# Expert table with rows of x1, mean and scale; the residual added by the experts; set-up loads in rows of 2 KB

## The diff under test

1. The table's rows hold x1 itself, then node, first choice, lead, mean and 1/deviation: 261 numbers instead of 259. Routing doesn't normalise; its logits are formed from x1 with centred router weights, and scaled afterwards. Routing doesn't store x1.
2. The experts normalise their rows, and the expert that is a row's first choice adds x1. The output is filled with zeros during the edge phase, 25 stores.
3. Rows in routing have eight slots instead of four (two for x1 and four for z before); the wait ahead of a send is for the same send of the pair before.
4. Routing and experts are two blocks of the program. The rows of a block of experts have four slots and are loaded two blocks ahead. The scatter of an expert block waits for the block before only where the expert changes, and otherwise for the one before that.
5. Set-up: edge lists are loaded in rows of 512 numbers (2 KB) instead of 128; the second copy of the source list (`wide`) is made on chip; three vectors are loaded as rows and turned; the clears wait for the weights.

```diff
-        raw = {k: sb(f"raw_{k}", [P, ETILES, P], dt) for k, dt in ...}
+        raw = {k: sb(f"raw_{k}", [P, LTILES, LONG], dt) for k, dt in ...}
...
-            tiles, long_row = BFULL // SPAN, BATCH * P
-            for half in (0, SPAN):
-                act.dma_start(wide[half:half + SPAN, 0:tiles, :], ...
...
-            act.wait_ge(s_clear, 6)
+            act.wait_ge(s_clear, 5)
+            act.wait_ge(s_w, WEIGHTS)
+            act.nop(nofuse=True)
             for acc, n in clears[:READY]:
                 act.dma_start(clear_rows(acc, n), zeros).then_inc(s_zeroed, 16)
...
+            for to, bits in ((wide[0:SPAN], (P - 1) * P), (wide[SPAN:P], P - 1)):
+                nc.vector.tensor_scalar(to[:, 0:BTILES:2, :], upper, bits, None, ALU.bitwise_and).then_inc(s_masked, 1)
...
+            def blank_out(n):
...
+                    act.dma_start(out[bass.ds(n * BLANK * P, BLANK * P), :].rearrange("(p a) d -> p (a d)", a=BLANK),
+                                  blank).then_inc(s_blankout, 16)
...
 # routing, SyncE
-                sp.dma_start(pair_of(out, i), x1[:, u % 2]).then_inc(s_x1st[u % 2], 16)
...
 # routing, GpSimd
-                    if not below(i, 2):
-                        pool.wait_ge(s_sent[u % 2][c][m], 16 * turns_before(i, u))
+                        if not below(i, 1):
+                            pool.wait_ge(s_sent[c][m], 16 * i)
...
 # routing, VectorE
-            for c in range(2):
-                last = nc.vector.tensor_scalar(z[:, u, c, 0:D], x1[:, s, c, :], mv[:, s, c, 0:1], scl[:, s, c:c + 1],
-                                               ALU.subtract, ALU.mult)
-            last.then_inc(s_z, 1)
...
-            nc.vector.tensor_tensor(lg[:], logit, br[:].rearrange("p (a e) -> p a e", a=1).to_broadcast([P, 2, NE]),
-                                    ALU.add).then_inc(s_lg, 1)
+                for c in range(2):
+                    last = nc.vector.scalar_tensor_tensor(out=lg[:, c, :], in0=logit[:, c, :], scalar=row[:, u, c, RSTD:RSTD + 1],
+                                                          in1=brc[:], op0=ALU.mult, op1=ALU.add)
...
 # experts, VectorE
+                for c in range(2):
+                    last = nc.vector.tensor_scalar(zn[:, s, c, :], row[:, u, c, 0:D], row[:, u, c, MEAN:MEAN + 1],
+                                                   row[:, u, c, RSTD:RSTD + 1], ALU.subtract, ALU.mult)
...
+                    last = nc.vector.tensor_scalar(xe[:, s, c, :], row[:, u, c, 0:D], own[:, s, c:c + 1], None, ALU.mult)
...
-                nc.vector.tensor_scalar(y[:, s, c, :], y[:, s, c, :], share[:, s, c:c + 1], None,
-                                        ALU.mult).then_inc(s_y, 1)
+                    nc.vector.scalar_tensor_tensor(out=y[:, s, c, :], in0=y[:, s, c, :], scalar=share[:, s, c:c + 1],
+                                                   in1=xe[:, s, c, :], op0=ALU.mult, op1=ALU.add).then_inc(s_y, 1)
...
 # experts, GpSimd
+                        before_landed = pool.value_load(hold[0:1, bass.ds(q, 1)], min_val=16, max_val=16 * (BLOCKS + 1) // 2)
+                    for c in range(2):
+                        pool.wait_ge(s_add[1 - s][c], before_landed)
```

More of the change, by code:

```diff
@@ L54 @@
 ROW = D + 3
+NODE, FIRST, LEAD, MEAN, RSTD = range(D, D + 5)
+FULL_ROW = D + 5
 TABLE_ROWS = NE * REGION + CAP
@@ L88, in build @@
         expert = sb("expert", [1, BLOCKS], I32)
+        hold = sb("additions_to_land", [1, BLOCKS], I32)
+        landed = sb("additions_so_far", [1, BLOCKS + 1])
         ones = sb("ones", [P, P])
@@ L183, in setup_phase @@
         block = ctx.enter_context(nc.Block(no_gpsimd_drain=True))
[L184 to L188, removed]
+        full_tiles = BFULL // P
+        rest_rows = BFULL - full_tiles * P
+        rest = E - BFULL * LONG
+        assert full_tiles == LTILES - 1 and rest_rows < LREST
         WSPAN, WBAD, WPLAN, WLOCAL = 3, 11, 16, 21
@@ L226, in _ @@
             load_edges(sp, raw["dst"], t["dst"], s_dst)
[L227 to L230, removed]
+            load_end(sp, raw_end, t["dst"], s_dst)
+            for to, a in small:
+                sp.dma_start(to, a).then_inc(s_small, 16)
@@ L266, in _ @@
             for to in (srcf, wtf, dstf):
-                for four in FOURS:
+                for i in range(LTILES):
                     act.wait_ge(s_turn, n + 1)
-                    nc.scalar.copy(to[:, four[0] * P:(four[-1] + 1) * P], psum[n % 4][:, 0:len(four) * P]).then_inc(s_taken, 1)
+                    chunks, held = chunks_of(to, i)
+                    nc.scalar.copy(chunks, turned_of(psum[n % 4], held)).then_inc(s_taken, 1)
                     n += 1
-            act.wait_ge(s_masked, 2)
+            act.wait_ge(s_masked, 4)
             nc.scalar.copy(edges["packed"][:], wide[:])
@@ L332, in _ @@
             step(nc.vector.tensor_scalar(tgen[:], tfit[:], -1.0, 1.0, ALU.mult, ALU.add))
-            for i in range(ETILES):
+            for i in range(LTILES):
                 last = nc.vector.tensor_scalar(flt["loc"][:, i, :], flt["dst"][:, i, :], tbase[:, i:i + 1], tfit[:, i:i + 1],
@@ L385, in _, with turn_tile, turn @@
             turned = [0]
-            def turn(a, fours):
-                for four in fours:
+            def turn_tile(bank, a, i):
+                for r in range(BATCH):
+                    mm = nc.tensor.transpose(bank[:, r * P:(r + 1) * P], a[:, i, r * P:(r + 1) * P], ident[:])
+                return mm
+            def turn(a):
+                for i in range(LTILES):
                     n = turned[0]
@@ L392, in turn @@
                         pe.wait_ge(s_taken, n - 3)
-                    for i in four:
-                        mm = nc.tensor.transpose(psum[n % 4][:, (i - four[0]) * P:(i - four[0] + 1) * P], a[:, i, :], ident[:])
-                    mm.then_inc(s_turn, 1)
+                    turn_tile(psum[n % 4], a, i).then_inc(s_turn, 1)
                     turned[0] += 1
@@ L573, in edge_phase @@
         s_ffn = sem("m_expert_weights")
+        s_blankout = sem("m_output_cleared")
+        BLANK = 4
+        blank = zeros[:, (CLEAR_ROWS - 1 - BLANK) * D:(CLEAR_ROWS - 1) * D]
+        assert CLEAR_ROWS - 1 == NE * HC and BLANK == HC and (DOUBLES - 1) * BLANK * P < N <= DOUBLES * BLANK * P
         block = ctx.enter_context(nc.Block(no_gpsimd_drain=True))
@@ L1445, in pair_of, with over_turns @@
     return a[bass.ds(i * width, width), :].rearrange("(a p) d -> p a d", p=P)
-def over_fours(engine, body):
-    whole = PAIRS // DEPTH - 1
-    for i in range(2 * DEPTH):
-        body(i, i % DEPTH)
+def over_turns(engine, body):
+    whole = PAIRS // TURN - 1
+    for i in range(2 * TURN):
+        body(i, i % TURN)
     with engine.Fori(2, whole) as k:
-        for u in range(DEPTH):
-            body(DEPTH * k + u, u)
-    for i in range(whole * DEPTH, PAIRS):
-        body(i, i % DEPTH)
+        for u in range(TURN):
+            body(TURN * k + u, u)
+    for i in range(whole * TURN, PAIRS):
+        body(i, i % TURN)
@@ new lines, in route_phase, with sb, sem, visits @@
+def route_phase(nc, scratch, psum, ident, ones, iota8, lower, run, nodes, ffn, iotaq, base, offset, expert, landed, hold):
+    with ExitStack() as ctx:
+        def sb(name, shape, dt=F32):
+            return ctx.enter_context(nc.sbuf_tensor(name, shape, dt))
+        def sem(name):
+            return ctx.enter_context(nc.semaphore(name))
+        xin = sb("r_xin", [P, DEPTH, 2, D])
+        agg = sb("r_agg", [P, DEPTH, 2, NACC // 2, 2, D])
+        row = sb("r_row", [P, TURN, 2, FULL_ROW])
+        wrg = sb("r_wr_gamma", [P, HALF, NE])
+        wrb = sb("r_wr_beta", [P, HALF, NE])
+        wrc = sb("r_wr_centred", [P, HALF, NE])
+        brc = sb("r_bias_all", [P, NE])
+        xf = sb("r_xf", [P, 2, HALF, 2 * P])
+        pos = sb("r_pos", [P, 2, 2, 2], I32)
+        posf = sb("r_posf", [P, 4])
+        idxf = sb("r_idxf", [P, 2, 2])
+        hot = sb("r_hot", [P, 2, 2, NE], BF16)
+        lowerb = sb("r_lower", [P, P], BF16)
+        onesb = sb("r_ones", [P, P], BF16)
+        place = sb("r_place", [P, 2, 2, NE])
+        stat = sb("r_stat", [P, 2, 6])
+        vs = sb("r_vs", [P, 2, 2])
+        std = sb("r_std", [P, 2, 2])
+        lg = sb("r_lg", [P, 2, NE])
+        top = sb("r_top", [P, 2, NE])
+        idx = sb("r_idx", [P, 2, NE], U32)
+        gamma, beta, wrt, br, wl = ffn["gamma"], ffn["beta"], ffn["wrt"], ffn["br"], ffn["wl"]
+        aggT = sb("r_aggT", [P, 2, HALF, 2 * P])
+        s_ld = [sem(f"r_loaded{u}") for u in range(DEPTH)]
+        s_ld4 = [sem(f"r_sums_loaded{u}") for u in range(DEPTH)]
+        s_half = sem("r_two_and_two_summed")
+        s_at = sem("r_sum_turned")
+        s_atc = sem("r_sum_turned_out")
+        s_rest = sem("r_weighed")
+        s_sum = sem("r_sum")
+        s_st = sem("r_stat_step")
+        s_std = sem("r_std")
+        s_scl = sem("r_scale")
+        s_wr = sem("r_router_weights")
+        s_wrs = sem("r_router_sums")
+        s_T = sem("r_turned")
```

(198 more changed lines are left out.)

1082 lines of the change are left out of this document (449 added, 633 removed).

## The program it belongs to

```python
xn = _layernorm(x, axis=-1)
x = x + _L0_gnn_ref(xn, src, dst, edge_weight, ...) + _L0_mix_ref(xn[None], ...)[0]      # x1
x = x + _L0_ffn_ref(_layernorm(x, axis=-1)[None], ...)[0]

# in _L0_ffn_ref (K = 2, E = 8, H = 512): x is normalised once more, times gamma plus beta
logits = jnp.einsum('bsd,de->bse', xn, Wr) + br
top_vals, top_idx = jax.lax.top_k(logits, K)
w = jax.nn.softmax(top_vals, axis=-1)
...
for e in range(E):
    h = jax.nn.gelu(jnp.einsum('bsd,dh->bsh', xn, W1[e]) + b1[e], approximate=False)
    y_e = jnp.einsum('bsh,hd->bsd', h, W2[e]) + b2[e]
    y = y + y_e * w_full[..., e, None]
```

## Baseline

| what | value |
|---|---|
| time, median of 3 runs | 4420.47 us |
| the profiled execution: own time / span | 4432.27 us / 4430.6 us |
| granted TensorE clock, mean | 0.863 |
| busy: PE / DVE / ACT / POOL | 77% / 56% / 38% / 70% |
| HBM read / written | 249.82 MB / 390.09 MB |
| set-up, until the first scatter | 0 to 159 us |
| edge phase | to about 3258 us |
| routing, 49 pairs | about 3258 to 3630 us |
| experts, 105 blocks | to 4430 us |
| table<-r_z,r_pos (sends) on POOL | x196, 1047 ns each |
| out_dram<-x_y,x_node on POOL | x210, 1550 ns each |

### One profiled run, no edit

How to read it: one execution, slowest core, us unless ns; L and a number is a source line. 1 busy time by engine, 2 the same in 40 slices (tenths; PEclk the granted TensorE clock), 3 DMA queues, 4 the chain that set the end, 5 groups by cost and what they waited for, 6 DMA issues and landing times. The chain is left out here.

```text
span 4430.6 us, 85530 instructions
## 1 busy us (share of the span) xinstructions
PE 3395.1 (77%) x16628; PEld 2807.8 (63%) x16629; DVE 2498.3 (56%) x11386; ACT 1684.6 (38%) x3095; POOL 3117.7 (70%) x2088
## 2 busy tenths in 40 slices
PE   1467666667677677887888888888768869999999
PEld 1355555555555555666666666666557758888888
DVE  3577777665565556666666666666548862222222
ACT  1233333344444443444444444444312224444443
POOL 0488888888888888888888888888855553444444
PEclk7688788878888888888888888888879979999999
DMA  9888888877777777777777777777789965555555
GB/s 375 245 147 155 147 147 152 156 120 118 116 107 118 116 112 110 105 109 108 102 107 109 108 101 107 109 106 103 91 208 293 282 215 140 138 142 140 142 141 122
DMA packets 587717, 638.95 MB, mean 144 GB/s; under 512 B 60524, under 2 KB 550852, under 8 KB 585986
## 3 DMA queue, kind: packets, MB, share of 16 engines
q0 software_dynamic: 279264, 269.84, 48.0%
q1 hardware_dynamic: 261722, 273.19, 21.0%
q10 hardware_dynamic: 46664, 95.18, 5.8%
HBM read 249.82 MB, written 390.09 MB: 144 GB/s over the span
## 5 line engine op out<-in xcount | busy, mean ns | idle before, releaser
L823 POOL DMA_INDIRECT agg<-msg,sidx x1664 | 2584.2, 1553 | 667.6 <-issue 403.9
L1127 PE MATMUL bank<-rows,Cmat 128*128 x3328 | 1029.8, 452 | 170.3 <-ACT msg L1320 109.5
L1320 ACT COPY msg<-bank 128x512 f32<-128x512 f32 x832 | 486.3, 585 | 1481.7 <-DMA agg<-msg,sidx 1214.3
L1127 PEld LDWEIGHTS bank<-rows,Cmat 128*128 128x128 f32 x3328 | 702.4, 225 | 349.5 <-issue 254.7
L878 DVE SCALAR_TENSOR_TENSOR sidx<-seen_sum,trash,srcf 128x4 int32<-128x4 f32 x416 | 92.6, 223 | 1020.5 <-DMA agg<-msg,sidx 1014.7
L2093 POOL DMA_INDIRECT out_dram<-x_y,x_node x210 | 325.5, 1550 | 465.7 <-DMA out_dram<-x_y,x_node 357.2
L861 DVE TENSOR_SCALAR Emat<-bank,srcf,wtf 128x128 f32<-128x128 f32 x1664 | 565.1, 400 | 0.0
L1111 PEld LDWEIGHTS bank<-Emat,pick 128*128 128x128 f32 x3328 | 518.0, 226 | 43.0 <-issue 19.0
L1111 PE MATMUL bank<-Emat,pick 128*128 128x128 f32 x3328 | 527.4, 311 | 1.7 <-DVE seen L865 1.7
L1102 PE MATMUL bank<-packed,both 128*128 (+1 forms) x416 | 187.8, 452 | 438.2 <-DVE seen L865 429.0
L865 DVE SCALAR_TENSOR_TENSOR seen<-bank,srcf,prior 128x128 f32<-128x128 f32 x1664 | 480.0, 343 | 0.0
(11 more groups left out here) (245 smaller groups left out, 4136.3 us busy)
## 6 DMA issues: line engine op xcount, KB each, us to landing
x_w<-in_L_ffn_W_dram SPq DMA_DIRECT2D x105, 512.0 KB, 4.0
agg<-expert_rows ACTq DMA_DIRECT2D x12, 4224.0 KB, 62.6
r_agg<-agg SPq DMA_DIRECT2D x196, 256.0 KB
x_zin<-table SPq DMA_DIRECT2D x105, 259.0 KB, 3.9
window_raw<-in_x_dram SPq DMA_DIRECT2D x208, 128.0 KB
agg<-msg,sidx POOLq DMA_INDIRECT x1664
xn_rows<-n_xn ACTq DMA_DIRECT2D x49, 256.0 KB
xn_turned<-n_xnT ACTq DMA_DIRECT2D x49, 256.0 KB
```

The source lines that it names most:

```text
L823: pool.indirect_dma_start(scratch["agg"][r][:, :], bass.IndirectOffsetOnAxis(ap=sidx[:, j:j + 1], axis=0), msg[:, j % (2 * BATCH), :], Non ...
L1127: mm = nc.tensor.matmul(M[p][:, (q % 2) * D:(q % 2 + 1) * D], Cmat[:, b % 2, q, :], rows[:, bass.ds(slot, 1), :], start=True, stop=True)
L1320: nc.scalar.copy(msg[:, at:at + 2, :].rearrange("p q c -> p (q c)"), M[p][:, :]).then_inc(s_msg, 1)
```

## Timing with the edit

About level: a run takes 0.29% less time than it did.

The changed kernel takes 4411.05 us (median of 9 runs, 4407.01 to 4413.84), the kernel before 4422.88 us (9 runs). The ratio is 0.9971, with an interval of 0.9962 to 0.998: faster by 11.8 us, where 32 us were forecast.

A forecast was written before the change was run, and what follows sets the result against it. The prediction took VectorE and the DMA engines, both nearly full, to bound routing, and TensorE the experts. It summed 4420 - 34 - 10 + 8 + 4 = 4388 us, with 4350 to 4425 us as the range.

The forecast's parts named there:

- Both VectorE and the DMA queues limit routing; each pair gains 0.7 us, 34 us in all: Routing: normalisation off VectorE (0.85 us a pair) and store off queues (about 0.9 us) gain 0.7 us from 49 pairs, -34 us.
- The wait for the last pair's send, if landings are slow, makes the kernel slower: Routing, strongest opposing case: a pair takes 8.6 us, 1.3 us more, kernel near 4486 us; slower by over 0.2% given 0.11.
- The set-up starts its clears about 10 us earlier: Set-up: without the second source-list copy and with 2 KB rows, clears start and end earlier, scatters follow: -10 us.
- The zeros cost the edge phase 8 us: Edge stage: blanking the 12.8 MB output there makes additions land later, allowed +8 us.
- Splitting routing and experts costs 4 us: Start of the experts: their first weights and rows are no longer fetched inside the routing block, +4 us.
- The experts are bound by TensorE and hide the new VectorE work: Expert stage: TensorE is the bound and the new VectorE work fits beside it; no term in the sum.

## Looking back

### Why the prediction was right in its direction and wrong in its size

The main cause: routing got shorter because the normalisation left VectorE. With it put back alone, the kernel took 4431.95 us instead of 4411.05. That is more than the whole gain of 11.8 us. The set-up won some 5 to 6 us besides. A part of both was taken back by a tighter wait on the sends and by a longer loop. With two sends of a kind in flight instead of one, and nothing else changed, the kernel took 4398.44 us; with the routing loops written out, and nothing else changed, 4405.52 us.

- **Both VectorE and the DMA queues limit routing; each pair gains 0.7 us, 34 us in all.** This step failed. Half of it was wrong in kind: the queues, at a share of 0.92 and 286 GB/s, had room. With the 256 KB store of each pair put back the kernel was 2.4 us slower, 0.05 us a pair, not 0.9, and the queues reached a share of 1.00 at 315 GB/s from 3300 to 3400 us, where the kernel before had 0.95 at 297 GB/s. The other half was right in kind: putting the 0.85 us a pair back on VectorE cost 20.9 us, 0.43 us a pair, because half of it went into time in which VectorE had stood still: its waits for landings fell from 11.4 to 3.5 us of 200. Routing from first to last send shortened by 17.7 us against the first profile of the kernel before and by 10.4 us against a second one.
- **The wait for the last pair's send, if landings are slow, makes the kernel slower.** It was treated as an alternative, all or nothing, and left out of the sum. The wait was there, at 0.26 us a pair where the alternative had 1.3: VectorE and GpSimd waited for landings in many pairs, and with two sends in flight, as in the kernel before, the kernel was 12.6 us faster (14.4 us in the stage). This is the main missing term. With it removed, routing is 313.1 us, 24.8 to 32.1 us below the kernel before: near the 34 us that were forecast.
- **The longer loop body had no term.** With eight pairs in the body VectorE stood still for 6.05 and 5.18 us at the two jumps back, with no releaser but "issue"; with four pairs, in the kernel before, the gap at this place was 0.34 us. Written out without loops, the kernel took 5.5 us less. Between 3400 and 3600 us the queues that carry instructions moved 20 packets with the body of eight pairs, and none in the kernel before; two of the 20 fall in the first gap. Packets alone don't stop VectorE: written out, the kernel moved 23 in the same time without such a gap. The Trainium skill, page "Runtime: NRT & Kernel Launch", section "Instruction fetch mechanics", says that fetching is sequential in a window of two pages, and that a taken branch whose target lies outside it waits for the target page. The trace agrees in where the gaps are; that the fetch itself is what VectorE waits for is the reading, not measured directly.
- **Eight slots instead of two and four were passed over as neutral.** They are needed: with four slots, and with them four pairs in the loop body, the kernel took 4443.63 us, as x1 is written into the sent row at the start of a pair and waits there for the slot's sends (38.2 us of 200).
- **The set-up starts its clears about 10 us earlier.** Failed as put: they were issued at 25.82 us against 26.39 (24.80 in a second profile), since they now wait for the weights. The first scatter still starts 5.2 to 6.3 us earlier. In both kernels the DMA engines are full from 30 to 150 us (shares of 0.98 to 1.03); in the first 30 us the share fell from 0.96 to 0.54. Less traffic ahead of the clears is thus the likely source of these us, which no run here tested alone. That wait isn't a loss: without it the clears were issued at 12.70 us, the first scatter came 10.5 us later and the kernel took 4417.61 us.
- **The zeros cost the edge phase 8 us.** Wrong: nothing could be measured. Without them the phase took 3100.8 us, with them 3097.6, at the same pace of GpSimd, and the kernel took 4409.42 us, within its noise.
- **Splitting routing and experts costs 4 us.** Last send to first addition took 25.4 us after, 25.2 and 24.8 before: at most 0.6 us.
- **The experts are bound by TensorE and hide the new VectorE work.** Right: 765.3 us against 765.4 and 767.2, with TensorE busy throughout and VectorE busy for 296 instead of 159 us of 600.

The effects of the single changes don't add up: put back or taken out one at a time, the normalisation, the store, the wait and the loops give 19.1 + 5.5 - 14.4 - 6.8 = 3.4 us for the routing stage, which got 10.4 to 17.7 us shorter. One may hide a part of another, but no run has both the normalisation and the old wait.

What stays open: the stages of the profiled executions differ by 18 to 22 us, the medians by 11.8 us. Both profiles of the kernel before lie above its median, and no trace of a median execution is there to say in which stage the rest lies.

The gap at the jump back of four pairs in the kernel before, in VectorE's timeline:

```profile
3412.68 0.17 DVE L1676 TENSOR_TENSOR r_lg<-bank,ffn_br 128x16 f32<-128x16 f32 x1 [0.34 <-issue]
```

The instruction packets of the changed kernel (packets, MB, share of the DMA engines), first from 3400 to 3600 us, then in the first gap, 3425.7 to 3431.7 us; the same view of the kernel before, 3400 to 3600 us, has no such line:

```profile
q14 instruction: 15, 0.12, 0.2%
q8 instruction: 5, 0.08, 0.2%
```

```profile
q14 instruction: 2, 0.02, 0.6%
```

### What to carry to other kernels

When work leaves the engine that sets a pipeline's pace, look at every wait that the same edit tightens, and price it in the sum: here a wait that was one pair tighter cost 12.6 us, as much as the 11.8 us that the whole change gained. DMA engines that are busy for 0.92 of the time aren't thereby the limit; adding the traffic back told it in one run (2.4 us). A row that is written early and sent late needs slots for the whole distance between. Look too at what the slots do to the loop: here they doubled the body, and its two jumps back cost 5.5 us together. Whether eight slots could be had with a shorter body wasn't tried.

### What the runs showed of the hardware that wasn't expected

- A jump back over a body of eight pairs stopped VectorE for 6.05 and 5.18 us (4.1 to 7.1 us over six traces); over a body of four pairs it took 0.3 to 0.5 us. The kernel with the body of four moved no instruction packet from 3400 to 3600 us, the one with eight moved 20.
- The DMA engines took the store's traffic in routing (a share of 1.00 and 315 GB/s from 3300 to 3400 us, instead of 0.91 and 275 GB/s) with the whole kernel 2.4 us slower.
- Seven clears of 4.2 MB issued at 12.7 instead of 25.8 us had VectorE's first work on the weights start only at 83.8 us instead of 39.7.
- The same kernel's routing took 345.2 us in one profile and 337.9 us in another, although the two executions took 4432.27 and 4428.52 us.
